# ViT block with routed experts on one core: the attention output projection moved into the second softmax pass

## The chip, the cores and the metric

One Trainium2 chip, one of its cores. The metric is device time of one execution in microseconds (us). TensorE (PE) does the matmuls, VectorE (DVE), ScalarE (ACT) and GpSimd (POOL) the element-wise work, and SyncE (SP) issues most transfers. Each engine runs its own instruction stream in order; the streams meet only at semaphores.

## What is computed

The reference, cut to what matters:

```python
h = einsum('bhid,oi,od->bho', x, weighted_sum, weight)      # tokens: 8 x 512 x 256
h = concatenate([cls_tok, h], axis=1)                       # 8 x 513 x 256
z = layernorm(h)
q, k, v = split(z @ w_qkv.T + b_qkv)                        # seen as 16 "heads" of 16 channels
p = softmax(einsum('bnhd,bngd->bnhg', q, k) * C**-0.5)      # per token, over its 16 heads
a = einsum('bnhg,bngd->bnhd', p, v)
h = h + transpose(a, (0, 2, 1, 3)).reshape(B, N, C) @ w_out.T + b_out
z2 = layernorm(h)
# router: softmax over 8 experts, top 2, weights normalized
h = h + sum over the two experts of w_e * (silu(z2 @ W_gate_e + b) * (z2 @ W_up_e + b)) @ W_out_e
```

The attention is inside a token: 16 heads of the same token look at each other. The reshape after it mixes tokens of one image, so the rows that the output projection reads can only be formed once a whole image's attention output has been written to memory.

## The kernel before

The program has three stages: `attend_stage` (tokens, attention, router, and the splitting of expert weights), `expert_stage` (40 tiles of 256 routed tokens), `combine_stage`. The change lies in the loop of `attend_stage`, for `i` from -1 to 18, which is written out in each engine's stream by hand. The order in which code stands in each block is the order of the work; nothing reorders it.

The 33 tiles of 128 tokens (the last holds the eight class tokens) are handled in pairs. Step `i` of the loop does, for different pairs:

- for pair `i + 2` the token matmuls (`tokens`, L783), copied by ScalarE (`copy_h`, L590) and normalized on VectorE (`layer_stats`, `layer_norm`) with a root on GpSimd (`root`, L494 and L496);
- for pair `i + 1` the transposes (L693), queries (L756), keys (L765), the two halves of the values (`make_v`, L773), their split in fp16 halves, and the way through SyncE's DMAs to the layouts `qst` and `kst`, last of which is `reorder` on VectorE (L1073, one big copy for each);
- for pair `i` the attention, in eight bursts of four blocks and two passes: first `logits` (L713) with the maxima on VectorE (`largest`, L954), the turned maxima (L719), sent to `qst` by DMA (`store_max`); then `keyed` (L732, the logits less their maximum), `exponent` on ScalarE (L596) and `values` (L748). Burst 3 ends the first tile, burst 7 the second; `normalize` (L977, L985) divides by the sums;
- for the two tiles `att_tiles(i)`, of pair `i - 3` or so, the output projection: SyncE writes an image's attention output to memory in odd steps (`store_att`) and loads it back as rows (`load_rows`, tile `rows`); TensorE transposes (`transpose_att`, L685), ScalarE copies (`copy_attt`, L570), TensorE projects (`project`, L793 and L795), VectorE adds and takes statistics (`residual`, L991 to L995), GpSimd takes the root (`root2`, L502 and L504);
- for the tiles `z2_tiles(i)`, those projected one step earlier, the second normalization (L1004), the fp16 rows (`row_high`, `row_low`, `row_copy` L609), the transposes (L671) and the router (`route`, L808); in odd steps from 5 on the ranking of a finished image (`ranking`, L817 to L822) and its scatter by GpSimd (L513), which waits for the row copies;
- one expert's weights over two steps: in an even step VectorE takes the largest (`weight_size`) and GpSimd the maximum across partitions (`weight_max`, L520); in the odd step after it VectorE makes the scale (`weight_scale`, from L1081 on), ScalarE the high half (`split_high`, L620), VectorE the low half (`split_low`). They stand early in the odd step's queues: the scale ahead of the maxima of bursts 2 and 3, the high half ahead of `high` (L585) for the queries.

The transposes and the projections of attention rows stand between the last token matmul and the first `keyed`, with the second half of the values among them. GpSimd's order in a step is `scatter`, two `root`, two `root2`, then `weight_max` in even steps:

```python
for n in pair_of(i + 2):
    root(n)
for n in att_tiles(i):
    root2(n)
if i >= 0 and i % 2 == 0 and (e := i // 2) < E:
    weight_max(e)
```

The projection writes to the bank that the keys and the router use too (`KY_BANK`), so projection `n` waits until residual `n - 1` has read it. The transposes share one bank (`T2_BANK`) with those of the router.

Of the kernel before, what the change touches and what calls it, by code (L numbers as in the profile page):

```python
# [45 lines left out]
NB = KA // BLK  # L46
# [114 lines left out]
def routed_in(i):  # L161

    if i == LAST + 1:
        return [B - 1, B]
    return [(i - 5) // 2] if i >= 5 and i % 2 else []
# [41 lines left out]
def attend_stage(nc, banks, kept, x_t, cls, tok_w, tok_ws, w_qkv, b_qkv, w_o, b_o, w_router, w_gu, h, att_dram,  # L207
# [9 lines left out]
    with ExitStack() as ctx:  # L217
# [340 lines left out]
        def _(act):  # L558
# [65 lines left out]
            for i in range(-1, LAST + 2):  # L624
                z2s, atts = z2_tiles(i), att_tiles(i)
                early, ahead = pair_of(i + 1), pair_of(i + 2)
                todo = bursts_of(i)
                full = len(todo) == NB
                for k in range(len(early)):
                    copy_z1t(i + 1, k)  # L630
                if i >= 1 and i % 2 and (e := i // 2) < E:
                    split_high(e)
                if early:
                    high(i + 1, 0, QV_BANK, q_done, q_high, q_stacked)
                    high(i + 1, 1, KY_BANK, k_done, k_high, k_stacked)
                for n in z2s:
                    row_high(n)
                for n in z2s:
                    copy_z2t(n)
                for n in ahead[0:1]:  # L640
                    copy_h(n)
                for g in routed_in(i):
                    router_exp(g)
                if not full:
                    for n in ahead[1:2]:
                        copy_h(n)
                    for n in atts:
                        copy_attt(n)
                    for x in todo:
                        exponent(i, x)  # L650
                    for n in z2s:
                        row_copy(n)
                else:
                    for n in ahead[1:2]:
                        copy_h(n)
                    for n in atts:
                        copy_attt(n)
                    for b, x in enumerate(todo):
                        exponent(i, x)
                        if b == 5:  # L660
                            for n in z2s:
                                row_copy(n)

        @block.tensor
        def _(pe):
# [162 lines left out]
            for i in range(-1, LAST + 2):  # L828
# [64 lines left out]
                        transpose_z2(n)  # L893
                    route(unit, y_before, k_now)
                rl_now = max(0, i - 3)
                for n in atts[0:1]:
                    transpose_att(n)
                if early:
                    make_v(i + 1, 1)
                for n in atts[0:1]:  # L900
                    project(n, k_now, rl_now)
                for n in atts[1:]:
                    transpose_att(n)
                    project(n, k_now, rl_now)
                if not full:
                    for b, x in enumerate(todo):
                        keyed(i, b, x)
                        values(i, b, x)
                    for g in routed_in(i):
                        ranking(g)  # L910
                else:
                    keyed(i, 0, todo[0])
                    for b in range(NB):
                        if b + 1 < NB:
                            keyed(i, b + 1, todo[b + 1])
                        if b == 2:
                            for g in routed_in(i):
                                ranking(g)
                        values(i, b, todo[b])

        @block.vector
        def _(dve):
# [211 lines left out]
            for i in range(-1, LAST + 2):  # L1134
                z2s, atts, early, ahead = z2_tiles(i), att_tiles(i), pair_of(i + 1), pair_of(i + 2)
                todo = bursts_of(i)
                if i >= 2:
                    for tau in range(1, len(pair_of(i - 1))):
                        normalize(i - 1, tau)
                for b, x in enumerate(todo[0:2]):  # L1140
                    largest(i, b, x)
                for n in z2s:
                    second_norm(n)
                if i >= 1 and i % 2 and (e := i // 2) < E:
                    weight_scale(e)
                for b, x in enumerate(todo[2:4]):
                    largest(i, b + 2, x)
                if early:
                    low(i + 1, 0, QV_BANK, q_high, q_split)
                for b, x in enumerate(todo[4:8]):  # L1150
                    largest(i, b + 4, x)
                if todo:
                    split_max(i)
                if early:
                    low(i + 1, 1, KY_BANK, k_high, k_split)
                if i == 2:
                    dve.wait_ge(later_in, 16 * (4 + len(kept["consts"])))
                    dve.tensor_copy(count[:, :], tab[:, T_BASE:T_BASE + E])
                    dve.tensor_copy(target[:, :, :].rearrange("p t k -> p (t k)"), tab[:, T_TARGET:T_FAR])
                    split_bias(dve, bias_split, bo[:, :], bo_parts, bo_rest[:, :], id32[0:3, 0:3])  # L1160
                for n in ahead[0:1]:
                    layer_stats(n)
                if early:
                    copy_v(i + 1, 0)
                for n in ahead[0:1]:
                    layer_norm(n)
                for n in z2s:
                    row_low(n)
                for unit in units_of(z2s):
                    copy_rl(unit)  # L1170
                for g in routed_in(i):
                    route(g)
                    if i > LAST:
                        weights_of(g)
                        slots_of(g)
                if i >= 0 and i % 2 == 0 and (e := i // 2) < E:
                    weight_size(e)
                if i >= 1 and i % 2 and (e := i // 2) < E:
                    split_low(e)
                for g in routed_in(i) if i <= LAST else []:  # L1180
                    weights_of(g)
                for n in ahead[1:2]:
                    layer_stats(n)
                    layer_norm(n)
                if early:
                    copy_v(i + 1, 1)
                for n in atts:
                    residual(n)
                if early:
                    if i == -1:  # L1190
                        dve.wait_ge(masks_stored, 16 * 4)
                    reorder(i + 1, qs1, q_stacked, qst, q_ordered)
                    reorder(i + 1, ks1, k_stacked, kst, k_ordered)
                for g in routed_in(i) if i <= LAST else []:
                    slots_of(g)
                if todo:
                    normalize(i, 0)

            dve.wait_ge(rank_read, B + 1)
# [323 lines left out]
```

## Time and profile before

| | |
|---|---|
| median of 3 timed runs | 1259.88 us (1256.71 to 1262.8) |
| the profiled execution | 1246.64 us |
| its span in the trace | 1244.4 us |
| TensorE busy | 1049.9 us, 84% of the span |
| VectorE busy | 539.3 us, 43% |
| ScalarE busy | 372.7 us, 30% |
| GpSimd busy | 254.2 us, 20% |
| DMA, mean | 100 GB/s |

The profile is of one execution. A "busy" share says how long an engine had an instruction in work, not at what rate: TensorE's clock is reported apart, as the granted share of 2.4 GHz. The span is cut in 40 slices of 31 us; the loop of `attend_stage` fills about the first 26, the experts the rest but one or two.

### The profile page before, as it was taken

How to read it: one execution, taken by the hardware profiler on the slowest of the kernel's cores; microseconds unless marked ns; L12 is line 12 of the kernel's file. 1: busy time of each engine (PE TensorE's matmuls, PEld its weight loads, DVE VectorE, ACT ScalarE, POOL GpSimd, SP SyncE). 2: the span in 40 equal slices, each digit the busy share in tenths (PEclk: the TensorE clock that was granted, in tenths of full speed). 3: DMA queues.
4: the chain of work that ended last, by engine and by line, in shares of the span. 5: the costliest groups of instructions: out<-in, count | busy, mean ns of one | idle time of the engine just before them, and what ended most of it. 6: DMA issues, size and time to landing. Idle time of an engine off the chain costs nothing. (4 is left out here: it accounts for less than half of the span.)

```text
span 1244.4 us, 20839 instructions
## 1 busy us (share of the span) xinstructions
PE 1049.9 (84%) x6430; PEld 836.6 (67%) x6431; DVE 539.3 (43%) x1285; ACT 372.7 (30%) x695; POOL 254.2 (20%) x303
## 2 busy tenths in 40 slices
PE   2789899899899999898998885249999999999940
PEld 1667677677677767766776572138888888888830
DVE  4466536634666363466354513303233333333316
ACT  1122223222234223223223221124444444444410
POOL 2100012222141420330420403302112122121210
PEclk9879959756899576689576755569999999999975
DMA  4434432521453422523321301266311111111119
GB/s 148 135 85 143 113 113 48 164 96 22 107 172 98 150 54 72 152 65 99 112 47 45 101 18 48 98 270 226 104 58 60 51 51 52 56 54 58 33 38 368
DMA packets 143542, 123.97 MB, mean 100 GB/s; under 512 B 82968, under 2 KB 118079, under 8 KB 140272
## 3 DMA queue, kind: packets, MB, share of 16 engines
q1 hardware_dynamic: 132256, 101.97, 28.1%
q0 software_dynamic: 6976, 16.89, 3.8%
q10 hardware_dynamic: 4240, 4.20, 1.0%
q8 instruction: 41, 0.67, 0.2%
q14 instruction: 29, 0.24, 0.1%
HBM read 68.72 MB, written 42.58 MB: 89 GB/s over the span
## 5 line engine op out<-in xcount | busy, mean ns | idle before, releaser
L748 PE MATMUL bank<-vb,prob 128*128 128x96 f32 x1026 | 204.2, 367 | 9.7 <-ACT prob L596 9.7
L748 PEld LDWEIGHTS bank<-vb,prob 128*128 128x128 f32 x1026 | 181.6, 268 | 26.6 <-issue 22.5
L1384 PE MATMUL bank<-zt,gu 128*128 128x256 f16 x640 | 175.4, 274 | 3.4 <-DMA down<-in_w_down 3.4
L1385 PE MATMUL bank<-zt,gu 128*128 128x256 f16 x640 | 175.4, 274 | 0.0
L1386 PE MATMUL bank<-zt,gu 128*128 128x256 f16 x640 | 175.3, 274 | 0.0
L1362 DVE SCALAR_TENSOR_TENSOR hid<-bank,bu,sg 128x256 f32<-128x256 f32 x160 | 77.4, 484 | 217.8 <-ACT sg L1320 217.7
L1395 PE MATMUL bank<-down,hid 128*128 x640 | 159.9, 383 | 0.0
L1320 ACT ACTIVATE sg<-bank,bg,inv_scale 128x256 f32<-128x256 f32 x160 | 90.2, 563 | 178.7 <-PE bank L1386 150.3
L1299 POOL DMA_INDIRECT expert_out<-yw,zg x80 | 78.8, 985 | 309.7 <-ACT yw L1328 297.5
L596 ACT ACTIVATE prob<-bank,att_scale 128x512 f32<-128x512 f32 (+1 forms) x129 | 86.5, 683 | 162.8 <-PE bank L732 162.8
L783 PE MATMUL bank<-wtok,xs 128*128 128x256 f32 x512 | 128.5, 388 | 0.0
L1395 PEld LDWEIGHTS bank<-down,hid 128*128 128x128 f32 x640 | 112.2, 190 | 11.3
L954 DVE TENSOR_REDUCE nmx<-bank 128x4 f32<-128x512 f32 (+1 forms) x129 | 87.6, 686 | 72.6 <-PE bank L713 72.0
L783 PEld LDWEIGHTS bank<-wtok,xs 128*128 128x128 f32 x512 | 92.0, 191 | 13.6 <-issue 0.2
L513 POOL DMA_INDIRECT routed<-zx,slot x66 | 66.3, 1004 | 81.3 <-ACT zx L609 62.9
L502 POOL TENSOR_SCALAR rstd<-mv 128x1 f32<-128x1 f32 (+1 forms) x33 | 54.3, 1645 | 136.7 <-DVE mv L995 136.7
L494 POOL TENSOR_SCALAR rstd<-mv 128x1 f32<-128x1 f32 x33 | 7.6, 232 | 352.0 <-DVE mv L934 344.9
L977 DVE RECIPROCAL rc<-bank 128x16 f32<-128x16 f32 (+1 forms) x33 | 8.4, 254 | 157.7 <-PE bank L748 157.7
L713 PEld LDWEIGHTS bank<-kst,qst 56*128 56x128 f16 x513 | 33.7, 105 | 58.9 <-issue 40.1
L1385 PEld LDWEIGHTS bank<-zt,gu 128*128 x640 | 62.9, 98 | 15.2
L1384 PEld LDWEIGHTS bank<-zt,gu 128*128 x640 | 62.9, 98 | 13.8 <-issue 5.1
L713 PE MATMUL bank<-kst,qst 56*128 56x128 f16 x513 | 59.6, 248 | 12.0 <-DVE kst L1073 9.4
(164 smaller groups left out, 1320.6 us busy)
## 6 DMA issues: line engine op xcount, KB each, us to landing
xs<-in_x_t SPq DMA_DIRECT2D x32, 512.0 KB, 7.6
zg<-routed SPq DMA_DIRECT2D x40, 258.0 KB, 2.6
gu_in<-in_w_gu SPq DMA_DIRECT2D x8, 1024.0 KB, 7.3
gu_halves<-gu SPq DMA_DIRECT2D x8, 1024.0 KB, 5.2
gu<-gu_halves SPq DMA_DIRECT2D x8, 1024.0 KB, 5.5
eo<-expert_out SPq DMA_DIRECT2D x8, 1024.0 KB, 13.9
qs<-hl SPq DMA_DIRECT2D x102, 64.0 KB
ks<-hl SPq DMA_DIRECT2D x102, 64.0 KB, 2.6
```

Of the source, the lines that this page charges most:

```text
L596: act.activation(prob[:, x % PR, :, :].rearrange("p j m -> p (j m)")[:, 0:cols], L_BANK[x % 2][:, 0:cols], ACT.Exp, scale=att_scale[:, :]) ...
L713: last = pe.matmul(L_BANK[x % 2][:, j * P:(j + 1) * P], qst[r, s, k % KB, :], kst[r, s, k % KB, :], start=True, stop=True)
L748: last = pe.matmul(dst, prob[:, x % PR, j, :], pair, start=True, stop=True)
L783: last = pe.matmul(H_BANK[:, 0:C], xs[:, n % XR, c * P:(c + 1) * P], wtok[:, c, :], start=c == 0, stop=c == XC - 1)
L954: dve.tensor_reduce(nmx[:, b * BLK:b * BLK + blocks], L_BANK[x % 2][:, 0:blocks * P].rearrange("p (j m) -> p j m", j=blocks), AX.X, ALU.ma ...
L1299: pool.indirect_dma_start(out=expert_out[:, :], out_offset=bass.IndirectOffsetOnAxis(ap=zg[:, s, t, ROW - 1:ROW].bitcast(U32), axis=0), in ...
L1320: act.activation(sg[:, c, :], GU_BANK[c][:, 0:TR], ACT.Silu, scale=inv_scale[:, bass.ds(e, 1)], bias=bg[:, bass.ds(e * MC + c, 1)]).then_i ...
L1362: dve.scalar_tensor_tensor(hid[:, s % 2, c, :], GU_BANK[c][:, TR:2 * TR], bu[:, bass.ds(e * MC + c, 1)], sg[:, c, :], ALU.add, ALU.mult).t ...
L1384: pe.matmul(dst, hi, z_hi, start=k == 0, stop=False)
L1385: pe.matmul(dst, hi, z_lo, start=False, stop=False)
L1386: last = pe.matmul(dst, lo, z_hi, start=False, stop=k == KC - 1)
L1395: last = pe.matmul(Y_BANK[t][:, 0:C], hid[:, s % 2, c, t * P:(t + 1) * P], down[:, bass.ds(e * (MC * C) + c * C, C)], start=c == 0, stop=c ...
```

## The change

Only the order in four streams changes, and only in full steps (`i` from 1 to 16). No operation is added or dropped. TensorE goes from the last token matmul to the second pass at once; the second half of the values comes between its first two keyed bursts and the first values; the transposes of the two tiles follow bursts 2 and 4, the projections bursts 3 and 5. ScalarE's copies of transposed rows follow exponentials 3 and 5, the row copies the last one. VectorE adds the residuals after the first `normalize`, one ahead of the keys' `reorder` and one behind it. GpSimd and SyncE keep their order.

```diff
@@ -653,13 +653,13 @@
                 else:
                     for n in ahead[1:2]:
                         copy_h(n)
-                    for n in atts:
-                        copy_attt(n)
                     for b, x in enumerate(todo):
                         exponent(i, x)
-                        if b == 5:
-                            for n in z2s:
-                                row_copy(n)
+                        if b in (3, 5):
+                            for n in atts[b // 2 - 1:b // 2]:
+                                copy_attt(n)
+                    for n in z2s:
+                        row_copy(n)
 
         @block.tensor
         def _(pe):
@@ -893,16 +893,12 @@
                         transpose_z2(n)
                     route(unit, y_before, k_now)
                 rl_now = max(0, i - 3)
-                for n in atts[0:1]:
-                    transpose_att(n)
-                if early:
-                    make_v(i + 1, 1)
-                for n in atts[0:1]:
-                    project(n, k_now, rl_now)
-                for n in atts[1:]:
-                    transpose_att(n)
-                    project(n, k_now, rl_now)
                 if not full:
+                    if early:
+                        make_v(i + 1, 1)
+                    for n in atts:
+                        transpose_att(n)
+                        project(n, k_now, rl_now)
                     for b, x in enumerate(todo):
                         keyed(i, b, x)
                         values(i, b, x)
@@ -913,10 +909,18 @@
                     for b in range(NB):
                         if b + 1 < NB:
                             keyed(i, b + 1, todo[b + 1])
+                        if b == 0 and early:
+                            make_v(i + 1, 1)
                         if b == 2:
                             for g in routed_in(i):
                                 ranking(g)
                         values(i, b, todo[b])
+                        if b in (2, 4):
+                            for n in atts[b // 2 - 1:b // 2]:
+                                transpose_att(n)
+                        if b in (3, 5):
+                            for n in atts[b // 2 - 1:b // 2]:
+                                project(n, k_now, rl_now)
 
         @block.vector
         def _(dve):
@@ -1184,16 +1188,26 @@
                     layer_norm(n)
                 if early:
                     copy_v(i + 1, 1)
-                for n in atts:
-                    residual(n)
+                full = len(todo) == NB
+                if not full:
+                    for n in atts:
+                        residual(n)
                 if early:
                     if i == -1:
                         dve.wait_ge(masks_stored, 16 * 4)
                     reorder(i + 1, qs1, q_stacked, qst, q_ordered)
+                if full:
+                    normalize(i, 0)
+                    for n in atts[0:1]:
+                        residual(n)
+                if early:
                     reorder(i + 1, ks1, k_stacked, kst, k_ordered)
+                if full:
+                    for n in atts[1:]:
+                        residual(n)
                 for g in routed_in(i) if i <= LAST else []:
                     slots_of(g)
-                if todo:
+                if todo and not full:
                     normalize(i, 0)
 
             dve.wait_ge(rank_read, B + 1)
```

TensorE in step 4, from the last token matmuls (L783) to the second pass, before. L685 is a pair of transposes, L773 half of the values, L793 and L795 a projection, L732 keyed logits, L748 values:

```order
L783 MATMUL bank<-wtok,xs 128x256 x4
L685 MATMUL bank<-id,rows 128x128 x2
L773 MATMUL bank<-wv,z1t 128x256 x2
L793 MATMUL bank<-bo_parts,ones 128x256
L795 MATMUL bank<-wo,attt 128x256 x2
L685 MATMUL bank<-id,rows 128x128 x2
L793 MATMUL bank<-bo_parts,ones 128x256
L795 MATMUL bank<-wo,attt 128x256 x2
L732 MATMUL bank<-qst,kst 128x128 x8
L748 MATMUL bank<-vb,prob 128x2x48 x4
```

The same place in the change:

```order
L783 MATMUL bank<-wtok,xs 128x256 x4
L732 MATMUL bank<-qst,kst 128x128 x8
L773 MATMUL bank<-wv,z1t 128x256 x2
L748 MATMUL bank<-vb,prob 128x2x48 x4
L732 MATMUL bank<-qst,kst 128x128 x4
L748 MATMUL bank<-vb,prob 128x2x48 x4
L732 MATMUL bank<-qst,kst 128x128 x4
L748 MATMUL bank<-vb,prob 128x2x48 x4
L685 MATMUL bank<-id,rows 128x128 x2
L732 MATMUL bank<-qst,kst 128x128 x4
L748 MATMUL bank<-vb,prob 128x2x48 x4
L793 MATMUL bank<-bo_parts,ones 128x256
```

The second pass begins with the first row behind the token matmuls. The first transposes stand behind three groups of values, the first projection one group later; the second ones follow in the same way two groups further on.

VectorE in step 4, from the second half of the values on, before. L991 to L995 are a residual with its statistics, L1073 the two reorders, L977 and L985 a normalization:

```order
L968 TENSOR_TENSOR vs<-bank,bv 128x256
L991 TENSOR_TENSOR h<-bank,h 128x256
L994 BN_STATS stats<-h 128x6
L995 BN_AGGR mv<-stats 128x2
L991 TENSOR_TENSOR h<-bank,h 128x256
L994 BN_STATS stats<-h 128x6
L995 BN_AGGR mv<-stats 128x2
L1073 COPY qst<-qs 128x2048
L1073 COPY kst<-ks 128x2048
L977 RECIPROCAL rc<-bank 128x16
L985 TENSOR_TENSOR att<-bank,rc 128x16x16
```

And in the change, whose lines are four further on (L995 to L999 a residual, L1077 the reorders, L981 and L989 a normalization):

```order
L972 TENSOR_TENSOR vs<-bank,bv 128x256
L1077 COPY qst<-qs 128x2048
L981 RECIPROCAL rc<-bank 128x16
L989 TENSOR_TENSOR att<-bank,rc 128x16x16
L995 TENSOR_TENSOR h<-bank,h 128x256
L998 BN_STATS stats<-h 128x6
L999 BN_AGGR mv<-stats 128x2
L1077 COPY kst<-ks 128x2048
L995 TENSOR_TENSOR h<-bank,h 128x256
L998 BN_STATS stats<-h 128x6
L999 BN_AGGR mv<-stats 128x2
```

The first residual now stands behind the first normalization, between the two reorders, and the second behind the keys' reorder.

## Rows read from the trace of the kernel before

**Rows 1.** The page's clock line: 40 slices, tenths of full speed.
```profile
PEclk9879959756899576689576755569999999999975
```

**Rows 2.** Windows: us, busy us (x instructions) by engine, granted clock, DMA share, GB/s.
```profile
core 0: us, PE busy (x) PEld busy (x) DVE busy (x) ACT busy (x) POOL busy (x), PEclk, DMA share, GB/s
129.50:704.20 574.70, 526.88 (x2797) 403.24 (x2796) 298.81 (x725) 163.61 (x317) 130.38 (x147) 0.77 0.35 97
350.69:368.39 17.70, 17.31 (x103) 12.85 (x103) 12.39 (x26) 4.20 (x11) 7.05 (x9) 1.00 0.38 115
368.39:373.36 4.97, 3.99 (x19) 2.62 (x18) 3.04 (x8) 1.04 (x3) 1.45 (x4) 1.00 0.35 37
373.36:384.79 11.43, 10.79 (x98) 9.45 (x98) 5.57 (x7) 6.32 (x10) 4.50 (x3) 1.00 0.13 29
338.92:350.69 11.77, 11.12 (x105) 9.79 (x105) 6.36 (x12) 6.31 (x10) 6.17 (x5) 1.00 0.80 284
384.79:402.64 17.85, 17.46 (x103) 12.70 (x101) 13.06 (x46) 6.32 (x13) 1.24 (x3) 1.00 0.48 132
402.64:412.46 9.82, 6.25 (x19) 3.86 (x19) 5.98 (x18) 1.15 (x3) 1.58 (x4) 0.73 0.46 84
412.46:433.01 20.55, 20.11 (x106) 17.67 (x106) 6.47 (x12) 6.42 (x10) 9.00 (x7) 0.50 0.52 191
433.01:455.47 22.46, 22.43 (x102) 15.60 (x102) 12.51 (x26) 4.20 (x11) 4.16 (x6) 0.74 0.24 64
```

**Rows 3.** Whom TensorE waited for: us in total, times, longest.
```profile
PE bank L685 <- DMA rows<-att_dram: 28.0, 8, 6.0
...
PE bank L793 <- DVE h L991: 9.1, 8, 1.7
```

**Rows 4.** TensorE's timeline, junctions of steps 8 and 9: start, us, line, idle before.
```profile
368.39 0.38 PE L685 MATMUL bank<-id,rows 128*128 128x128 f32 x2
368.61 1.03 PE L773 MATMUL bank<-wv,z1t 128*128 128x256 f32 x4
369.57 0.28 PE L793 MATMUL bank<-bo_parts,ones 3*128 3x256 bf16 x1
...
370.75 0.38 PE L685 MATMUL bank<-id,rows 128*128 128x128 f32 x2
372.11 0.26 PE L793 MATMUL bank<-bo_parts,ones 3*128 3x256 bf16 x1 [0.98 <-DVE h L991]
...
374.63 1.10 PE L748 MATMUL bank<-vb,prob 128*128 128x96 f32 x8 [0.65 <-ACT prob L596]
...
405.69 0.44 PE L685 MATMUL bank<-id,rows 128*128 128x128 f32 x2 [3.05 <-DMA rows<-att_dram]
```

**Rows 5.** ScalarE's timeline, end of step 8 and start of step 9.
```profile
383.03 0.69 ACT L596 ACTIVATE prob<-bank,att_scale 128x512 f32<-128x512 f32 x1 [0.47 <-PE bank L732]
...
388.84 2.00 ACT L620 ACTIVATE gu<-gu_in,gmax 128x2048 f16<-128x2048 f32 x1 [2.28 <-DVE bu L1087]
```

**Rows 6.** GpSimd's timeline, step 8: a scatter, a root, the second root2, the reduction.
```profile
350.22 0.97 POOL L513 DMA_INDIRECT routed<-zx,slot  x1 [0.30 <-issue]
...
364.53 0.23 POOL L494 TENSOR_SCALAR rstd<-mv 128x1 f32<-128x1 f32 x1 [5.76 <-DVE mv L934]
...
374.66 3.80 POOL L502 TENSOR_SCALAR rstd<-mv 128x1 f32<-128x1 f32 x1 [1.17 <-DVE mv L995]
...
384.89 0.38 POOL L520 PARTITION_ALL_REDUCE gmax<-gmax  x1 [5.77 <-issue]
```

**Rows 7.** VectorE's timeline: second residual of step 8, then the scale in step 9.
```profile
373.47 0.42 DVE L991 TENSOR_TENSOR h<-bank,h 128x256 f32<-128x256 f32 x1 [0.94 <-PE bank L795]
...
387.76 0.15 DVE L1081 TENSOR_SCALAR gmax<-gmax 128x1 uint32<-128x1 uint32 x1
...
391.60 0.88 DVE L946 SCALAR_TENSOR_TENSOR hl<-bank,bqk,hl 128x256 f16<-128x256 f32 x2 [1.42 <-ACT hl L585]
```

**Rows 8.** SyncE's timeline, step 9: the four transfers of the maxima are issued.
```profile
398.05 2.49 SPq L357 DMA_DIRECT2D qst<-mxs  x4
```

**Rows 9.** DMA issues: times, KB each, median us from issue to landing.
```profile
qst<-mxs SPq DMA_DIRECT2D x68, 4.0 KB, 1.7
```

## The prediction

> **What bounds the kernel now.** I read the slices of the page first, then the stages of a few loop steps as windows, then who TensorE waited for, then the timelines of each engine at the seams. A step is one pass of the main loop, counted from one transpose of normalized tokens to the next: first pass (logits and their maxima, with queries, keys and token matmuls between), junction (transposes of attention rows, output projections), second pass (keyed logits, exponentials, values).
>
> TensorE is busy in nearly every slice, so little seems to be had. The clock line says otherwise: in the first 26 slices the granted clock goes up and down [rows 1]. Steps 3 to 15 take 574.70 us at a mean clock of 0.77 [rows 2]. Step 8 runs wholly at 1.00 (2.4 GHz): 17.70, 4.97 and 11.43 us. Step 9 has the same first pass (17.85 us at 1.00), then a junction of 9.82 us in which the clock falls, and a second pass at 0.50 (1.2 GHz) of 20.55 us, against 11.77 us in step 7 for the same work; the first pass behind it, step 10's, pays 22.46 us [rows 2]. Ahead of the fall TensorE sat idle: it waited 28.0 us in all for the attention rows (8 times) and 9.1 us for the residual that frees the projection's bank [rows 3]. In step 8 the junction and the first burst held only gaps of 0.98 and 0.65 us, and the clock stayed [rows 4]. So the junction costs twice: its gaps, and the low clock behind most of them.
>
> **The change, part by part.**
>
> *Junction.* None of its work goes; its place does. The second pass now begins right behind the last token matmul. At full clock, from starts in [rows 4]: a pair of transposes 0.22 us (368.39 to 368.61), the second half of the values 0.96 us (to 369.57), one projection 1.18 us (to 370.75). All of the junction's work in step 8 is 4.97 - 0.98 = 3.99 us. It is paid in full inside the second pass, TensorE being the busy engine. A burst there takes (11.43 - 0.65) / 8 = 1.35 us.
>
> *Wait for the first exponential, 0.65 us.* The half of the values (0.96 us) now lies in it: gone.
>
> *Wait for the residual, 0.98 us in step 8.* Projection two now stands two bursts behind projection one, 2.7 us and more. VectorE has the copy of the queries and a normalization ahead of that residual, but the normalization's input, burst 3, is done before projection one: gone.
>
> *Wait for the attention rows.* In step 9 they were there at 405.69 [rows 4], 20.9 us into the step. The first transpose now stands behind burst 2 and one more keyed part: 17.85 + 0.96 + 3 x 1.35 + 0.3 = 23.2 us into the step. Covered by 2.3 us.
>
> *ScalarE.* Its copies of transposed rows stand between exponentials of 0.69 us [rows 5]; a burst leaves it half of its 1.35 us, and a projection of 1.18 us comes behind each copy. Nothing. The row copies move behind the last exponential, so the scatter on GpSimd begins with the next step and takes 8 x (0.97 + 0.30) = 10.2 us, while in step 8 GpSimd was wanted 13.8 us in (364.53) [rows 6]. Nothing; without that margin VectorE's token normalization would wait.
>
> *GpSimd, where a new wait comes.* The residuals' statistics now end late in the second pass, and in even steps GpSimd's queue has the weight maximum behind the second of them. In step 8 that residual began at 373.47 [rows 7], its statistics were there at 374.66, the root took until 379.12 (3.80 us of it beside VectorE's big copies), and the maximum across partitions came at 385.27, 0.5 us into step 9 [rows 6]. VectorE used it at 387.76, 3.0 us in [rows 7]: hidden. Now projection two ends 12.3 us into the second pass (all but 2.4 of its 14.5 us, and the hand-over), the statistics 1.2 us later, the root 0.9 us after that (0.23 and 0.66, no big copy beside it), and the reduction takes 385.27 - 379.12 = 6.15 us more: 20.5 us, against a pass of 14.5. It is ready 6.0 us into the odd step, 3.0 us late. Queued behind it: on VectorE the maxima of bursts 2 and 3; on ScalarE the 2.00 us high half of the weights and the queries' high halves [rows 5]; behind those VectorE's low half (391.60) and the maxima of bursts 4 and up. TensorE's logits 4 wait for maximum 2 (about 2 us), logits 6 for maximum 4 (about 1 us). I charge 3.0 us in each of six odd steps (5 to 15), 18 us. Bounds: 0 and 5 us a step.
>
> The long part of that reduction is 5.77 us without an instruction [rows 6]. The Trainium skill, "GPSIMD Engine Reference", section on instruction dispatch, says that the first call of a freshly loaded routine pays about 6 us of code load. Read as a cost of the first call alone, later calls would be prompt and the sum 18 us lower. The row is of the fifth reduction in the loop, and still pays: the row decides.
>
> *Sum of a step.* Even steps, and step 3: 17.70 + 3.99 + 10.78 = 32.5 us. Odd steps: 17.85 + 3.99 + (11.77 - 0.65) + 3.0 = 36.0 us. Steps 3 to 15 with the clock up: 7 x 32.5 + 6 x 36.0 = 443.5 us. The gain is 131 us. Steps 1 and 2 lose a 0.65 us wait each: 1.3 us. Step 16 has no token matmuls beside its logits; its keyed logits may wait for the maxima's transfer where they stood behind projections: 0, with 2 us either way. The tail and the expert stage are untouched.
>
> *Clock.* No second pass that began at 1.00 fell on the way (steps 1, 2, 4, 7, 8, 12, 15; two of them in [rows 2]), and what is added to it are wide matmuls. So I hold it there. The new stall of 2 us in odd first passes is like the gaps behind which the clock fell. Such a fall costs between nothing and 22.46 - 17.70 = 4.8 us [rows 2]; ten microseconds of dense token matmuls follow, and in such a stretch the clock came back in every step before. I take half of the six: +14 us.
>
> **Sum**: 1246.64 (the profiled run's own time; its span is 1244.4) - 131 - 1.3 + 14 = 1128 us. The median of the three timed runs, 1259.88, is 13 us above the profiled one, about what one more second pass at low clock and the first pass behind it cost; the change should take that away too, so I add nothing.
>
> **The rivals.**
>
> *A, the forecast*: 1114 (no fall) to 1143 (six falls). Chance 0.60.
>
> *B, the fall outlasts the first pass.* Then the second pass goes at 1.2 GHz with the moved work in it: 20.55 - 11.77 = 8.8 us, about 3.5 for the moved 3.99 us, which nearly doubles, and 4.8 in the next first pass: 17 us each. Three of six: 1114 + 51 + 14 = 1179; all six 1216 and up. For it: in step 9 the clock, once down, stayed down through all of the second pass. Against: the stall lies early, with dense work behind it. Chance 0.17.
>
> *C, no new stall*: the reduction lands in time, or there is slack that I don't see: 1114 - 18 = 1096. Against: the silence in the row. Chance 0.08.
> The rule of "GPSIMD Engine Reference" (the Trainium skill) in its first reading would lead here.
>
> *D, the transfer of the maxima comes late.* In step 9 SyncE issued it from 398.05 on for 2.49 us [rows 8], and landing takes 1.7 us [rows 9]: 17.5 us into the step. 3.0 us late makes 20.5, and the second pass starts at 20.9: a margin of 0.4 us. If it is short by 2 to 4 us in six steps: 1140 to 1152. Chance 0.11.
>
> *E, slower.* The junction's wide matmuls may be what carries the clock into the second pass; spread among narrow ones, with no dense block at the seam, every second pass may go down. The price is 17 us a step: 13 of them cost 221 us against 132 gained, 1335. It turns slower from 8 of the 13 steps on. Against: step 7's second pass kept 1.00 for 11.77 us of narrow work alone. Chance 0.04.
> The Trainium skill, "TensorE: Matmul & The Clock Gate", part on PE-mode transpose, says that transposes don't count as busy work for the clock. The change puts two pairs of them into each second pass, which leans to E; no row here separates them from the rest.
>
> **How the numbers follow.** Prediction: 1128. The range goes from C's 1096, less a little, to B with three or four steps: 1092 to 1195; it leaves out E and the worse part of B. A measurement of this kernel can tell about 0.5%, 6 us, from no change. A to D are faster by more: 0.95 with the mild end of E; within 0.5%: 0.01; slower: 0.04.
>
> **What would show it.** Right: a granted clock near 1.00 from step 3 to 15, no wait for the attention rows, none at the first exponential, second passes of about 14.5 us, even steps near 32.5 and odd ones near 36 us. The reduction ends some 6 us into odd steps, VectorE's scale waits for it, TensorE is idle at logits 4 and 6. Wrong: second passes at 0.50 (B or E), idle time ahead of the first keyed logits released by the maxima's transfer (D), or no wait for the reduction (C).

## The result and the profile after

| | before | after |
|---|---|---|
| median | 1258.3 us (1241.53 to 1262.8, 4 runs) | 1121.09 us (1114.45 to 1130.36, 4 runs) |
| profiled execution | 1246.64 us | 1124.17 us |
| span in the trace | 1244.4 us | 1121.9 us |

The ratio of the times is 0.8955, with a 95% interval of 0.8833 to 0.9076. It is faster by 137 us in the medians and by 122.5 us between the two profiled executions, which are what the traces below compare. Later batches timed the kernel before again, between 1212 and 1262 us, and one of the four timings of experiment 1 took 1671 us at a mean clock of 0.55; a ratio is taken over the quick part of such a spread alone, so medians and ratios need not say quite the same.

The page's clock line of the changed kernel, to be held against [rows 1]:

```profile
PEclk9879999899998989989885555899999999999975
```

Up to the middle of the line the low tenths are gone; one slice in two or three still has a small dent. The four fives behind them are step 16 and the tail of the stage, low in both kernels. Windows of the changed kernel, against [rows 2]: steps 3 to 15 as a whole, the first and the second pass of step 8, of step 9, and the second pass of step 15:

```profile
core 0: us, PE busy (x) PEld busy (x) DVE busy (x) ACT busy (x) POOL busy (x), PEclk, DMA share, GB/s
127.00:580.90 453.90, 428.96 (x2797) 327.72 (x2796) 295.77 (x724) 161.66 (x317) 103.67 (x146) 0.95 0.45 123
298.20:315.64 17.44, 17.05 (x100) 12.52 (x100) 12.30 (x26) 4.21 (x11) 8.72 (x10) 1.00 0.68 227
315.64:330.12 14.48, 14.48 (x115) 11.93 (x115) 8.62 (x15) 7.34 (x13) 3.98 (x6) 1.00 0.21 33
330.12:353.61 23.49, 20.66 (x105) 14.46 (x103) 13.02 (x46) 6.29 (x14) 1.32 (x4) 0.85 0.38 105
353.61:368.54 14.93, 14.93 (x124) 12.38 (x123) 12.20 (x30) 7.41 (x13) 4.07 (x6) 1.00 0.54 140
564.84:581.50 16.66, 16.66 (x123) 13.69 (x123) 10.83 (x25) 7.08 (x12) 3.33 (x4) 0.90 0.52 135
```

The first line settles where the time went. The same 2797 matmul instructions stand in it and in its counterpart of before. The stretch went from 574.70 to 453.90 us, 120.8 us of the 122.5. TensorE's busy time went from 526.88 to 428.96 us, 97.9 us less for the same instructions: that is clock. Its idle time went from 47.8 to 24.9 us: 22.9 us of closed gaps. Four fifths of the gain in this stretch are clock. In both second passes TensorE is busy for the whole window (14.48 of 14.48, 14.93 of 14.93).

Whom TensorE waited for in the changed kernel, against [rows 3]:

```profile
PE bank L713 <- DVE nmx L958: 19.2, 14, 2.7
...
PE bank L732 <- DMA qst<-mxs: 4.8, 4, 2.3
PE bank L685 <- DMA rows<-att_dram: 3.1, 1, 3.1
...
PE bank L748 <- ACT prob L596: 1.0, 2, 0.6
```

The attention rows cost 28.0 us before and 3.1 us now (once, in step 17, outside the full steps). In their place stand the maxima on VectorE, 19.2 us in 14 waits. The cause of those in odd steps is on three engines, shown here at the start of step 9. GpSimd's timeline, the end of step 8 (the second `root2` and the reduction), against [rows 6]:

```profile
329.33 0.22 POOL L502 TENSOR_SCALAR rstd<-mv 128x1 f32<-128x1 f32 x1 [1.70 <-DVE mv L999]
329.64 0.57 POOL L504 TENSOR_TENSOR rstd<-rstd,half 128x1 f32<-128x1 f32 x1
336.06 0.38 POOL L520 PARTITION_ALL_REDUCE gmax<-gmax  x1 [5.86 <-issue]
```

VectorE's timeline, the scale, then the low half of the queries, against [rows 7]:

```profile
336.47 0.15 DVE L1085 TENSOR_SCALAR gmax<-gmax 128x1 uint32<-128x1 uint32 x1 [3.19 <-POOL gmax L520]
...
340.32 0.88 DVE L950 SCALAR_TENSOR_TENSOR hl<-bank,bqk,hl 128x256 f16<-128x256 f32 x2 [1.61 <-ACT hl L585]
```

TensorE's timeline, logits 4 and 6 of step 9:

```profile
338.18 0.39 PE L713 MATMUL bank<-kst,qst 56*128 56x128 f16 x4 [2.22 <-DVE nmx L958]
...
341.86 0.61 PE L713 MATMUL bank<-kst,qst 56*128 56x128 f16 x4 [0.22 <-DVE nmx L958]
```

The reduction ends at 336.44, 6.3 us into the step; VectorE has stood 3.19 us; TensorE stands 2.22 us at logits 4. At logits 6 it waits only 0.22 us, since the clock has fallen by then (0.61 us for four logits where 0.39 is the figure at full clock) and TensorE comes later itself. In step 7, where the clock stayed, the two waits are 2.24 and 0.83 us.

Step times in us, from first logits to first logits (in step 16 to the start of its last values), read off the starts of L713 in each trace. The two right-hand kernels are experiments, below. Steps 8, 10, 12 and 14 are left out; after the change each took 32.4 us:

| step | before | after | reduction first | matmuls in the gaps |
|---|---|---|---|---|
| 3 | 47.4 | 31.1 | 31.1 | 39.7 |
| 4 | 37.2 | 32.4 | 32.4 | 34.1 |
| 5 | 48.7 | 38.6 | 32.8 | 37.7 |
| 6 | 47.0 | 32.4 | 32.4 | 34.1 |
| 7 | 40.9 | 36.5 | 32.7 | 37.7 |
| 9 | 48.5 | 38.3 | 32.7 | 38.3 |
| 11 | 49.9 | 39.5 | 33.2 | 38.1 |
| 13 | 50.8 | 39.5 | 32.8 | 37.7 |
| 15 | 39.8 | 36.5 | 44.6 | 40.1 |
| 16 | 36.5 | 36.6 | 36.8 | 28.8 |

### The profile page after: what moved, and what is told of

Its sections match the earlier page's. It is cut to its first block and busy times, and to the rows that moved or that the text cites. A ratio compares the mean times of both kernels' runs of the same rounds, so it can differ in the third digit from the quotient of the medians.

```text
span 1121.9 us, 20839 instructions
## 1 busy us (share of the span) xinstructions
PE 952.1 (85%) x6430; PEld 761.4 (68%) x6431; DVE 536.7 (48%) x1285; ACT 371.3 (33%) x695; POOL 229.1 (20%) x303
## 3 DMA queue, kind: packets, MB, share of 16 engines
q1 hardware_dynamic: 132256, 101.97, 31.1%
## 5 line engine op out<-in xcount | busy, mean ns | idle before, releaser
L748 PE MATMUL bank<-vb,prob 128*128 128x96 f32 x1026 | 147.5, 292 | 1.0 <-ACT prob L596 1.0
L748 PEld LDWEIGHTS bank<-vb,prob 128*128 128x128 f32 x1026 | 131.7, 201 | 12.2 <-issue 2.5
L783 PE MATMUL bank<-wtok,xs 128*128 128x256 f32 x512 | 137.2, 407 | 0.0
L783 PEld LDWEIGHTS bank<-wtok,xs 128*128 128x128 f32 x512 | 97.1, 202 | 15.6 <-issue 1.4
L713 PE MATMUL bank<-kst,qst 56*128 56x128 f16 x513 | 55.1, 233 | 28.8 <-DVE nmx L958 19.2
L713 PEld LDWEIGHTS bank<-kst,qst 56*128 56x128 f16 x513 | 31.1, 99 | 69.8 <-DVE nmx L958 38.8
L1399 PEld LDWEIGHTS bank<-zt,gu 128*128 x640 | 63.1, 99 | 15.3
L1398 PEld LDWEIGHTS bank<-zt,gu 128*128 x640 | 63.0, 98 | 13.7 <-issue 4.9
L1400 PEld LDWEIGHTS bank<-zt,gu 128*128 x640 | 63.1, 99 | 7.7
L1366 DVE SCALAR_TENSOR_TENSOR ye<-bank,inv_scale,bd 128x256 f32<-128x256 f32 x80 | 35.0, 479 | 62.1 <-PE bank L1409 62.1
L502 POOL TENSOR_SCALAR rstd<-mv 128x1 f32<-128x1 f32 (+1 forms) x33 | 29.4, 892 | 167.3 <-DVE mv L999 167.3
```

The lines of the kernel that those rows point to most:

```text
L713: last = pe.matmul(L_BANK[x % 2][:, j * P:(j + 1) * P], qst[r, s, k % KB, :], kst[r, s, k % KB, :], start=True, stop=True)
L748: last = pe.matmul(dst, prob[:, x % PR, j, :], pair, start=True, stop=True)
L783: last = pe.matmul(H_BANK[:, 0:C], xs[:, n % XR, c * P:(c + 1) * P], wtok[:, c, :], start=c == 0, stop=c == XC - 1)
L1398: pe.matmul(dst, hi, z_hi, start=k == 0, stop=False)
L1399: pe.matmul(dst, hi, z_lo, start=False, stop=False)
L1400: last = pe.matmul(dst, lo, z_hi, start=False, stop=k == KC - 1)
```

## The experiments

**1. The reduction ahead of the roots.** In GpSimd's stream of the changed kernel:

```diff
+                if i >= 0 and i % 2 == 0 and (e := i // 2) < E:
+                    weight_max(e)
                 for n in att_tiles(i):
                     root2(n)
-                if i >= 0 and i % 2 == 0 and (e := i // 2) < E:
-                    weight_max(e)
```

> The changed kernel, with GpSimd's maximum across partitions ahead of the two roots of the residuals instead of behind them. If the late reduction is what stalls VectorE and, through the maxima, TensorE at logits 4 and 6 of odd steps, the gaps of 2.2 to 2.7 us there go, no clock fall is left in steps 5 to 13, odd steps go from 36.5 to 39.5 us to about 33, and the whole loses about 31 us: near 1090. If something else in VectorE's or ScalarE's queue of odd steps (the halves of the weights) makes the stall, it stays within 5 us of the changed kernel's 1121.

Measured: 1106.79 us, 0.9064 of before (0.8913 to 0.9214). Windows of it, steps 5 to 14, then the second and the first pass of step 15; below them TensorE's first keyed logits of step 15:

```profile
192.10:518.20 326.10, 321.80 (x2192) 249.11 (x2192) 230.98 (x576) 126.67 (x250) 82.21 (x125) 1.00 0.49 135
535.40:562.80 27.40, 27.40 (x123) 22.04 (x124) 10.92 (x25) 7.19 (x12) 4.32 (x5) 0.50 0.32 82
518.18:535.35 17.17, 12.67 (x68) 8.57 (x68) 12.39 (x45) 5.83 (x12) 1.72 (x4) 0.77 0.27 71
```

```profile
535.35 1.03 PE L732 MATMUL bank<-qst,kst 58*128 58x128 f16 x8 [2.20 <-DMA qst<-mxs]
```

The mechanism is as expected: the stalls go, the clock stands at 1.00 for ten steps on end, odd steps take 32.7 to 33.2 us. The time fell by 14 us only, not by 31. Between the profiled executions it fell by 19 us: by the table 28 us were gained in steps 5 to 13, and step 15 gave 8 back, as its second pass ran wholly at 0.50, 27.40 us. Step 15 has no token matmuls, so its first pass is short and VectorE sets its pace. Its clock fell in that first pass already (0.77 in the window), behind a wait of 1.45 us for the maxima; then the maxima's transfer was late by 2.20 us, and the clock did not come back in this stage. In the changed kernel a wait of 2.34 us at the same place was followed by 3.4 us of low clock only (16.66 us at 0.90, above). How long the low clock lasts there changes from one execution to the next: in the repeat of this kernel (experiment 12) the wait was 2.75 us, and the pass took 16.65 us:

```profile
538.00:554.65 16.65, 16.65 (x123) 13.66 (x123) 10.44 (x25) 7.08 (x12) 3.28 (x4) 0.90 0.50 135
```

**2. The half of the values alone.** In the kernel before, `make_v(i + 1, 1)` of full steps moves behind `keyed(i, 1)`; on VectorE the residuals go ahead of `copy_v(i + 1, 1)`:

```diff
-                if early:
+                if early and not full:
                     make_v(i + 1, 1)
...
                             keyed(i, b + 1, todo[b + 1])
+                        if b == 0 and early:
+                            make_v(i + 1, 1)
```

> The kernel before, with one part of the change alone: the second half of the values between the first two keyed bursts and the first values (VectorE adds the residuals ahead of its copy, so that nothing waits in a circle). Transposes and projections stay ahead of the second pass. If idle time at the junction brings the clock down, the attention-row gaps of odd steps still do it, and only the 0.65 us gap of each step goes: 10 to 25 us less than before, 1235 to 1250. If the gap at the first exponential is what tips the clock in even steps, the falls of steps 6, 10 and 14 go as well, 17 us each, near 1195.

Measured: 1210.7 us, against 1242.28 for the kernel before in the same batch: 32 us less in the medians, outside both forecasts. Both kernels scatter widely, though: the two lower timings of this one, 1197 and 1198 us, are 23 us below the three lower ones of the kernel before (1212 to 1229), and 10 to 25 us had been expected of the gap alone. The waits for the attention rows stay (30.9 us in 8). Windows of two second passes, step 3 and step 9:

```profile
155.40:169.70 14.30, 14.30 (x103) 12.21 (x102) 6.08 (x9) 5.39 (x8) 0.79 (x2) 0.82 0.51 156
386.00:408.30 22.30, 22.30 (x111) 19.24 (x110) 7.17 (x14) 6.42 (x10) 5.83 (x7) 0.50 0.55 183
```

Second passes still begin at the low clock, but in steps 3, 5, 6, 7, 11, 12 and 15 of its profile the clock comes back after 4 to 5 us, as in the first line; only in steps 9 and 13 it stays down throughout, as in the second. In the kernel before, none that began low came back. What differs at their start is the wide value matmul between narrow ones and the missing 0.65 us gap; which of the two does it this run can't say. Neither forecast had the clock come back within a pass. Of the even steps from 4 on two began their second pass low (6 and 12), against three before (6, 10 and 14).

**3. Matmuls in the gaps.** The kernel before, with matmuls added that go to a bank nobody reads:

```diff
+                if full and i % 2 and atts:
+                    fill(6)
                 for n in atts[0:1]:
                     transpose_att(n)
...
                 for n in atts[1:]:
                     transpose_att(n)
+                    if full:
+                        fill(2)
                     project(n, k_now, rl_now)
```

> The kernel before, with added matmuls that compute nothing, in the places where TensorE idles at the junction: six (128x128 by 128x256, about 2.9 us at full clock) ahead of the first transpose in odd steps, two ahead of the second projection in every full step. Work is added, about 30 us of it, and none is moved. If idle time costs through the clock, second passes stay at 1.00 and it is about 100 us faster than before, near 1150. If the gaps cost only their own length, it is as slow as before or up to 15 us slower, near 1260. If it is the second pass's narrow matmuls that bring the clock down (case E), second passes still fall.

Measured: 1139.49 us, 0.9325 of before (0.9219 to 0.9431). A window over its steps 3 to 14, and one over step 5:

```profile
131.70:565.40 433.70, 414.07 (x2729) 321.26 (x2728) 273.01 (x657) 149.48 (x293) 122.88 (x141) 1.00 0.44 120
205.50:243.30 37.80, 36.13 (x241) 28.16 (x241) 25.38 (x76) 13.78 (x26) 8.93 (x11) 1.00 0.59 165
```

Nothing was moved, work was added, and 103 us of the batch's median went (82 us by the ratio of 0.9325). Second passes of narrow matmuls hold 1.00 through all of the steps. This is the plainest proof that idle time at the junction cost through the clock. The gaps did not go altogether: TensorE still waits 0.5 to 1.2 us for the attention rows in steps 5 to 13, and 0.65 us at the first exponential in every full step, and the clock stands through both. Behind the wait of 2.6 us that is left in step 3 it fell for 3.4 us, and was back at 1.00 before the second pass. Case E is not tested here, as the wide block stays at the seam. What speaks against E is the changed kernel itself, whose second passes of steps 3 to 14 hold 1.00 without that block.

**4. No wait for the attention rows.** The kernel before; the projection works on a resident tile of token weights instead of the attention rows:

```diff
-                    b = n // TPB
-                    pe.wait_ge(rows_loaded[b % 2], 16 * (b // 2 + 1))
-                    src = rows[:, b % 2, n % TPB, :]
+                    src = wtok[:, n % XC, :]
```

> The kernel before, but the transposes read a resident tile of token weights in place of the attention rows, so they wait for no load (the loads still run; the projection is of wrong rows). The gaps ahead of the first transpose go, 25 us in the loop; those of 0.98 and 0.65 us stay. If those long gaps bring the clock down, most low second passes of odd steps go too and the whole is near 1150 (1120 to 1180). If the two short gaps suffice by themselves, second passes are low about as often as before and only 25 us are gained: near 1233.

Measured: 1227.65 us, 1.0062 of before (0.9984 to 1.014), though 15 us less than before in the medians. The first forecast missed. The second named 1233, but as 25 us gained, and no such gain is clear of the scatter; the agreement in microseconds is luck. Whom TensorE waited for, its timeline at the junction of an odd step, then VectorE's at the same time:

```profile
PE bank L791 <- DVE h L989: 30.3, 12, 4.2
```

```profile
489.86 0.37 PE L791 MATMUL bank<-bo_parts,ones 3*128 3x256 bf16 x1 [4.20 <-DVE h L989]
```

```profile
483.37 2.34 DVE L1089 SCALAR_TENSOR_TENSOR gu<-gu_in,gmax,gu 128x2048 f16<-128x2048 f32 x1
...
489.19 0.41 DVE L989 TENSOR_TENSOR h<-bank,h 128x256 f32<-128x256 f32 x1
```

The gap of about 3 us ahead of the first transpose became one of up to 4.2 us ahead of the second projection; waits for the residual sum to 30.3 us, against 9.1 before. In odd steps VectorE's queue (top two, the low half of the weights, routing weights, a normalization) reaches the first residual only at 489.19, 6 us after the first transpose at 482.92. Before, the wait for the load hid this: in step 9 of [rows 4] the load is the long wait, 3.05 us, and the second projection then waited 0.52 us for ScalarE's copy, no longer for the residual. So two things were late at that place, and an earlier load alone gains next to nothing.

**5 and 6. The reduction twice.** The changed kernel, the reduction made twice in even steps from 4 on; first with a fill between the two, then with an add:

```diff
+                if e > 1:
+                    pool.partition_all_reduce(gmax_twice[:, 2 * e:2 * e + 1], gmax[:, 0:1], P, ...)
+                    pool.memset(gmax_twice[:, 2 * e + 1:2 * e + 2], 0.0)
                 pool.partition_all_reduce(gmax[:, 1:2], gmax[:, 0:1], P, ...)
```

> The changed kernel with the suspected cost doubled: in even steps from 4 on GpSimd makes the maximum across partitions twice, into a spare column first, with a small fill between. If the reduction sets when odd steps go on, its end moves from 6 us to some 12.5 us into them, TensorE's wait at logits 4 from 2.2 us to 8 or 9 us, and each of six odd steps gets 6 us longer or more with the clock behind it: 1155 to 1200. If the code load is paid once for both, or there is slack behind the reduction, the time moves by less than 10 us.

Measured: 1129.5 us, against 1121.25 for the changed kernel in the same batch. With `pool.tensor_scalar(..., half[:, :], EPS, None, ALU.add)` in place of the fill:

> As the doubled reduction, but with an add on GpSimd between the two in place of the fill. The fill brought no second silence of 5.5 us (the two reductions ended 0.4 us apart) and the time rose by only 8 us. If the silence is the price of going back to the reduction's code from an operation of the other kind, the add brings it back: the reduction ends about 12 us into odd steps, TensorE waits some 8 us at logits 4 of six odd steps, and it is 35 to 60 us above the change, 1155 to 1180. If it hangs on something else (the statistics' wait before it), it stays near 1129.

Measured: 1209.14 us. GpSimd's timeline of both, with the fill and with the add:

```profile
268.39 0.38 POOL L522 PARTITION_ALL_REDUCE gmax_twice<-gmax  x1 [6.05 <-issue]
268.64 0.16 POOL L523 MEMSET gmax_twice<- 128x1 f32 x1
268.72 0.42 POOL L524 PARTITION_ALL_REDUCE gmax<-gmax  x1
```

```profile
279.92 0.38 POOL L522 PARTITION_ALL_REDUCE gmax_twice<-gmax  x1 [5.83 <-issue]
287.26 0.25 POOL L523 TENSOR_SCALAR gmax_twice<-half 128x1 f32<-128x1 f32 x1 [6.97 <-issue]
293.81 0.38 POOL L524 PARTITION_ALL_REDUCE gmax<-gmax  x1 [6.30 <-issue]
```

The reduction itself is 0.4 us. The silence belongs to the change from elementwise arithmetic to the reduction and is paid again on the way back: 5.83, 6.97 and 6.30 us. A fill between changes nothing. The trace names what happens at each such change: a pair of instructions MODIFY_POOL_CONFIG on GpSimd, 36 in the changed kernel, 36 with the fill too, and 60 with the six adds, each of which brings two changes more. Experiment 1 pays in both directions as well, 5.90 us ahead of its reduction and 6.71 us behind it, but where nobody waits. With the reduction about 14 us later, TensorE's longest wait at logits 4 is 16.8 us and waits on the maxima sum to 101.2 us; the time rose by 88 us. The expectation had reckoned one extra silence, not two. There is no slack behind the reduction: rival C falls.

**7. The half of the values at the seam.** The changed kernel, with `make_v(i + 1, 1)` ahead of `keyed(i, 0)` again.

> The changed kernel, but the second half of the values goes back ahead of the first keyed logits; transposes and projections stay inside the second pass. The 0.65 us gap at the first exponential comes back in steps 1 to 16. If only its length counts: 10 us more than the change, near 1131, second passes at 1.00. If that gap, next to narrow matmuls, can tip the clock by itself, several second passes fall, 17 us each: 1150 to 1220.

Measured: 1142.51 us, 21 us above the changed kernel of the batch. Steps 4 to 14 run second passes at 1.00, even steps 0.7 us longer each. Step 15 gives 9.5 us of the 21, as its second pass took 25.7 us at a mean clock of 0.53 in this profile. So in the full steps with token matmuls the gap of 0.65 us costs its length. Whether it is what prolonged the low clock of step 15 is not shown: experiment 1 had the same long low pass without this gap, and its repeat had not.

**8. Spreading.** The changed kernel, with both transposes and both projections as one block behind burst 3.

> The changed kernel, but both transposes and both projections stand as one block behind burst 3, in the old order (transpose, project, transpose, project). If lateness alone is what the change brings (rows loaded, VectorE through with its queue), the time is that of the change within 10 us. If the spreading is needed to cover the copy (0.5 us) and the residual (1 us), each of 14 steps gets 1.5 us of gaps, 20 us in all, near 1142, and more than 1160 if these gaps bring the clock down in the second pass.

Measured: 1128.31 us, 7 us above the change. Rows of its block in step 6:

```profile
252.68 0.26 PE L793 MATMUL bank<-bo_parts,ones 3*128 3x256 bf16 x1 [0.52 <-issue]
...
254.75 0.26 PE L793 MATMUL bank<-bo_parts,ones 3*128 3x256 bf16 x1 [0.52 <-ACT attt L570]
```

Second passes get 1.1 us longer, the two gaps of 0.52 us. But the second residual comes earlier, the reduction with it, and odd first passes are 18.9 to 19.1 us instead of 21 to 24, as no clock falls in them. Steps 3 to 14 take 410.4 us, against 417.7 in the changed kernel and 414.1 in its repeat, so the block is even the better order there. What makes this kernel slower is step 15, 46.8 us against 36.5, which again runs its second pass at 0.50. Spreading the work bought nothing that these runs show; moving it later did.

**9 and 10. Steps 15 and 16.** Two ways to mend them, on top of experiment 1. The first fills the idle places with matmuls that compute nothing:

```diff
+                        if i == LAST - 2 and b in (5, 6):
+                            fill(3 if b == 5 else 1)
+                        if i == LAST - 1 and b >= 1:
+                            fill(1)
...
+                if full and i >= LAST - 2:
+                    fill(5)
```

> The changed kernel with the reduction ahead of the roots (as in the first experiment), and matmuls that compute nothing in the idle places of steps 15 and 16, where no token matmuls stand beside the logits: four among the logits of step 15, seven among those of step 16, five ahead of the second pass in both. If idle time and not the kind of work brings the clock down there, both second passes stay at 1.00, 12.5 us and 10 us less: near 1084. If the gaps are too many for it, it stays near the first experiment's 1107.

Measured: 1088.15 us, 0.8884 of before (0.8765 to 0.9003), against 1084 expected. Windows of the second passes of steps 15 and 16:

```profile
534.30:549.30 15.00, 15.00 (x122) 12.38 (x122) 9.89 (x25) 7.08 (x12) 3.28 (x4) 1.00 0.59 150
562.20:586.30 24.10, 23.43 (x109) 18.74 (x110) 2.75 (x8) 7.19 (x12) 1.58 (x4) 0.55 0.00 1
```

Step 15 is mended (15.00 us at 1.00), step 16 is not in this profile. The second way puts useful work at the seam: in those two steps transposes and projections go back ahead of the second pass.

> The changed kernel with the reduction first, but steps 15 and 16, which have no token matmuls, keep transposes, projections and the half of the values ahead of the second pass, as before. There the second pass waits for the maxima's transfer (2.2 us in step 15, 1.1 us in step 16), with projections elsewhere. If useful work at the seam hides that wait and keeps the clock, step 15 goes from 44.6 us to about 40 and the whole gains 5 us against the reduction first alone, near 1102. If the wait for the attention rows comes back there (6 us before), it gains nothing or loses up to 5 us.

Measured: 1111.17 us, against 1105.38 for experiment 1 beside it, so 6 us worse. The wait for the attention rows is back, 5.23 us in step 15, and both second passes are at the low clock.

**11 and 12. Repeats.** The changed kernel again:

> The changed kernel once more, so that the others of this batch have it on the same chip. 1121 within 10 us; odd steps between 36.3 and 40 us, even ones at 32.4.

Measured 1121.25 us, 0.9183 of before (0.904 to 0.9325); clock falls in the first passes of steps 5, 7 and 13 this time. Experiment 1 again:

> The reduction first, once more, beside the run above on the same chip: 1107 within 5 us.

Measured 1105.38 us, 0.9056 of before (0.8987 to 0.9124). The profiled execution took 1097.63 us, 7 us less than that of experiment 1; step 15 alone took 34.0 us in it, against 44.6.

## Why the prediction came out as it did

The forecast of 1128 us stands against 1121.09; the mechanism, gaps at the junction and the low clock behind them, is shown by the 97.9 us of busy time and by experiment 3. For steps 3 to 15 the sum gave 443.5 us and 14 for the clock, 457.5 together, and 453.9 were measured. Step by step:

- *Junction and step times.* 32.5 us for even steps, 32.4 measured, and for step 3, 31.1 measured; second passes 14.5 us (its own terms, 3.99 + 10.78, give 14.8), measured 14.48 and, with the ranking, 14.93. The waits at the first exponential and for the first residual are gone.
- *Attention rows.* No wait in full steps. But the reason given was half of it. The prediction took the load for the one late thing in odd steps; experiment 4 shows VectorE's residual late by 4.2 us behind it. The change cures both because it moves their user past both.
- *The new wait.* Ready 6.0 us into odd steps, measured 6.3; VectorE 3.0 us late, measured 3.19; TensorE 3.0 us in two places, measured 2.24 + 0.83 in step 7. Experiment 1 takes it away. The prediction was right to charge the silence to every reduction: 5.8 to 7.0 us are paid at each change between elementwise arithmetic and the reduction, also on the way back (experiments 1, 5 and 6). The Trainium skill, "GPSIMD Engine Reference", section on instruction dispatch, puts about 6 us on the first call to a freshly loaded kernel; the trace of the kernel before agrees in size, and shows it at each of the eight reductions, 47.6 us in all.
- *Clock in odd first passes.* Priced as three falls of 4.8 us, 14 us. In the profile four of steps 5 to 13 fell; against step 7's 36.5 us they cost 2.1, 1.9, 3.0 and 3.0 us, 10 us together. The count was too low and the price too high: a TensorE at half clock also waits less at logits 6. That 14 us stand against 10 is in part luck, as the two errors offset each other.
- *Case D.* Its margin of 0.4 us was real. The wait for the maxima's transfer shows at 0.46 us in step 7 and at 2.34 us in step 15. The failed part is step 15: it was summed as an ordinary odd step, though it has no token matmuls. Its first pass is bound by VectorE, the transfer is exposed, and its second pass is where a whole low pass can come: 16.66 us in the change, 27.40 in experiment 1, 16.65 in that one's repeat. The whole low pass is case B's price, 8.8 + 3.5 = 12.3 us forecast and 27.40 - 14.93 = 12.5 us measured, at a place the prediction did not name. In the changed kernel itself that price did not show. The step's total came out near the forecast by luck, 36.5 us against 36.0: a first pass shorter than reckoned (19.9 us against 20.9) made up for the longer second one.
- *Case E.* The narrow work held its clock: second passes at 1.00 in steps 3 to 14. The two pairs of transposes that each of them now holds, which in the prediction leaned to E, cost no clock there.
- *Step 16.* Forecast as unchanged within 2 us: 36.5 and 36.6 us.
- *Profile and median.* The profiled execution of before was 12 us quicker than the median, of after 3 us slower. The guess that the change would take that offset away held, and later timings of before, between 1212 and 1262 us, show how wide its clock alone scatters it.

## What to carry to other kernels

Where TensorE looks busy nearly all the time, multiply its busy time by the granted clock before believing it: in steps 3 to 15, closing 22.9 us of gaps brought 120.8 us, five times their length, and matmuls that compute nothing, put into the gaps, gained 103 us in the medians. When an operation waits, look at what else would be late at that place before making its input earlier; moving the waiting operation into a phase that has work on either side took care of both late inputs, and it is worth following what each moved instruction was ahead of in its own queue, GpSimd's most of all. The best version measured is the change with the reduction ahead of the roots and the idle places of steps 15 and 16 filled, 1088 us; with the reduction's new place alone it is 1105 to 1107.

## What the runs showed of the hardware

A change of routine on GpSimd costs 5.8 to 7.0 us in either direction between elementwise arithmetic and a reduction across partitions, with a pair of MODIFY_POOL_CONFIG in the trace each time, and nothing for a fill (experiments 1, 5 and 6). A single wait of 2.2 us among matmuls was followed by a fall of the clock in four of five odd steps (5 to 13) of the changed kernel, while gaps of 0.65 us, alone in a second pass, were followed by none in experiment 3. A second pass at 1.2 GHz came back to 2.4 GHz after 4 to 5 us where a wide matmul stood near its start (experiment 2) and never did in the kernel before; why is open.
